# Input products of a recurrence in four pieces, with matmuls without a reader in its other gaps

### Which function is being tuned?

```python
# graph layer: layernorm(x) @ e_weight, divided by the row sums of the graph, mixed over positions
agg = einsum('blu,blm->bmu', beta / norm, graph)
def step(h, x):                       # 256 steps, each for all 32 sequences
    h = tanh(x @ Wx + h @ Wh + b)
    return h, h
_, ys = scan(step, h0, swapaxes(agg, 0, 1))
x = x + swapaxes(ys, 0, 1)
# attention layer: keys and values are weighted sums of 16 table rows per head and position
kv_scores, indices = product_keys(layernorm(x))
k = einsum('bnhk,bnhkd->bnhd', kv_scores, keys_table[ind])
v = einsum('bnhk,bnhkd->bnhd', kv_scores, values_table[ind])
x = x + causal_attention(q, k, v) @ Wo
```

### What does the change do?

The product with Wx for the next block is split over columns into four products of 128 columns, behind steps 1 to 4 of a block; only the first carries the start flag of the bank. Behind every other step of the first 128, and of 72 of the later ones (the 24 before the first tile and two stretches of 24 in it), TensorE multiplies the identity by itself into bank 5, 128 columns, and nobody reads the result. The product for block 9 stays whole.

```diff
--- before.py
+++ after.py
@@ -50,6 +50,7 @@
 STEPS_START, STEPS_LN = 2, 2
 STEPS_BEFORE = 24
 STEPS_CHUNK = 6
+PIECES = 4
 
 
 HG = H - 1
@@ -733,10 +734,17 @@
             turn(NG // GROUPS - 1, last=True)
 
 
-            def input_product(bank_no, block):
-                nc.tensor.matmul(z_ps[bank_no][:, :], wx_sb[:, :],
-                                 h_all[:, bass.ds(block * STEPS, STEPS), :].rearrange("p t b -> p (t b)"),
-                                 start=True, stop=True)
+            def input_product(bank_no, block, piece=None):
+
+                first, count = (0, STEPS) if piece is None else (piece * STEPS // PIECES, STEPS // PIECES)
+                nc.tensor.matmul(z_ps[bank_no][:, B * first:B * (first + count)], wx_sb[:, :],
+                                 h_all[:, bass.ds(block * STEPS + first, count), :].rearrange("p t b -> p (t b)"),
+                                 start=(first == 0), stop=True, skip_group_check=True)
+
+            def keep_busy():
+
+                nc.tensor.matmul(bank[5][:, 0:128], ident[:, :], ident[:, :], start=True, stop=True,
+                                 skip_group_check=True)
 
             pe.wait_ge(agg_ready, NG + 2)
             input_product(0, 0)
@@ -748,13 +756,14 @@
                         nc.tensor.matmul(z_ps[k][:, B * s:B * s + B], wh_sb[:, :],
                                          h_ring[:, (k * STEPS + s - 1) % (2 * STEPS), :],
                                          start=False, stop=True, skip_group_check=True).then_inc(z_done, 1)
-                        if s == 1:
-
-                            input_product(1 - k, i * 2 + (k + 1))
+                        if 1 <= s <= PIECES:
+                            input_product(1 - k, i * 2 + (k + 1), s - 1)
+                        else:
+                            keep_busy()
 
             later_steps = iter(range(L // 2, L))
 
-            def recur(count):
+            def recur(count, busy=False):
 
                 for t in itertools.islice(later_steps, count):
                     b, s = divmod(t, STEPS)
@@ -762,8 +771,10 @@
                     nc.tensor.matmul(z_ps[b % 2][:, B * s:B * s + B], wh_sb[:, :],
                                      h_ring[:, 2 * STEPS - 1, :] if t == L // 2 else h_all[:, t - 1, :],
                                      start=False, stop=True, skip_group_check=True).then_inc(z_done, 1)
-                    if s == 1 and BLOCKS // 2 < b < BLOCKS - 1:
-                        input_product((b + 1) % 2, b + 1)
+                    if 1 <= s <= PIECES and BLOCKS // 2 < b < BLOCKS - 1:
+                        input_product((b + 1) % 2, b + 1, s - 1)
+                    elif busy:
+                        keep_busy()
 
             pe.wait_ge(weights_landed, 7 * 16)
             pe.wait_ge(setup, 2)
@@ -932,7 +943,7 @@
                         pe.wait_ge(*turned)
                         pe.sem_inc(gate, 1)
                     if kind == "r":
-                        recur(number(step))
+                        recur(number(step), True)
                     elif kind == "g":
                         turn_group(dn, c, number(step), at)
                     elif kind == "M":
@@ -981,7 +992,7 @@
             recur(STEPS - STEPS_START - STEPS_LN)
             pe.wait_ge(fill_ready, STAGED_FIRST + 2)
             input_product(1, BLOCKS // 2 + 1)
-            recur(STEPS_BEFORE)
+            recur(STEPS_BEFORE, True)
             tile(0, 0, None, None, (0, 1), FIRST_STEPS[0], FIRST_PLACE, FIRST_SEQ, first=True)
             with pe.Fori(0, B - 1) as n:
                 tile(n, 1, n, (n, 0), (n + 1, 0), PE_STEPS[1], PLACE[1], SEQ)
```

### Where does the old version spend its time?

How to read it: one execution, slowest core, us unless ns; L and a number is a source line. 1 busy time by engine, 2 the same in 40 slices (tenths; PEclk the granted TensorE clock), 3 DMA queues, 4 the chain that set the end, 5 groups by cost and what they waited for, 6 DMA issues and landing times.

```text
span 9479.9 us, 195566 instructions
## 1 busy us (share of the span) xinstructions
PE 8121.4 (86%) x50335; PEld 7137.7 (75%) x50335; DVE 7273.3 (77%) x30090; ACT 6114.9 (65%) x18725; POOL 6809.7 (72%) x7198
## 2 busy tenths in 40 slices
PE   6678888888888888888888888888888888888888
PEld 4577777777777777777777777777777777777777
DVE  2478778778778778778778778778778778778776
ACT  3356666666666666666666666666666666666665
POOL 0577777777777777777777777777777777777776
PEclk7689999999999999999999999999999999999999
DMA  2266667666666666666666667666666666667666
GB/s 64 81 196 224 227 215 232 223 219 226 230 214 229 227 220 222 225 216 229 224 219 227 223 219 230 228 214 229 225 219 228 224 217 228 225 218 230 225 219 206
DMA packets 668602, 2036.55 MB, mean 215 GB/s; under 512 B 150128, under 2 KB 177136, under 8 KB 667376
## 3 DMA queue, kind: packets, MB, share of 16 engines
q1 hardware_dynamic: 317968, 1074.93, 32.7%
q0 software_dynamic: 344832, 942.08, 32.4%
q10 hardware_dynamic: 4576, 5.44, 0.2%
HBM read 2017.66 MB, written 4.19 MB: 213 GB/s over the span
## 4 chain that ended last, share of the span: by engine, by line
DVE 32%; POOL 26%; issue 17%; PE 11%; ACT 8%; DMA 5%; ACTq 0%; DVEq 0%; POOLq 0%
POOL G L420 26%; DVE x_all L1172 8%; DMA G<-in_key_value_rows,idx 5%; DVE bank L1148 4%; PE bank L910 3%; ACT x_all L609 2%; DVE rowf L1302 2%; DVE hot L1297 2%; DVE hot L1290 2%; DVE spare L1185 2%; ACT diag L545 2%; PE bank L788 1%; PE bank L792 1%; DVE S L1181 1%; DVE S L1191 1%
## 5 line engine op out<-in xcount | busy, mean ns | idle before, releaser
L420 POOL DMA_INDIRECT G<-in_key_value_rows,idx x7184 | 6807.8, 948 | 2637.3 <-issue 2432.2
L910 PE MATMUL bank<-x_all 128*128 128x256 f32 x16128 | 3840.5, 386 | 74.7 <-ACT x_all L617 67.1
L910 PEld LDWEIGHTS bank<-x_all 128*128 128x128 f32 x16128 | 2993.4, 193 | 502.5 <-issue 142.8
L609 ACT ACTIVATE x_all<-x_all,e 128x128 f32<-128x128 f32 x8064 | 2542.9, 391 | 1052.6 <-DVE x_all L1172 1049.6
L1172 DVE SCALAR_TENSOR_TENSOR x_all<-counts,thr,bank 128x128 f32<-128x128 f32 x8064 | 2192.5, 340 | 153.5 <-ACT x_all L617 138.4
L617 ACT ACTIVATE x_all<-bank 128x512 f32<-128x512 f32 x2016 | 1180.4, 589 | 576.3 <-PE bank L896 404.8
L788 PE MATMUL bank<-diag,G 128*128 128x128 f32 x7168 | 1484.1, 291 | 18.3 <-ACT diag L545 8.7
L792 PE MATMUL bank<-G,diag 128*128 128x128 f32 x7168 | 1463.0, 288 | 0.0
L1148 DVE SCALAR_TENSOR_TENSOR bank<-G,w,bank 128x256 f32<-128x256 f32 x2925 | 1227.0, 482 | 259.6 <-DMA G<-in_key_value_rows,idx 232.3
L896 PE MATMUL bank<-ident,x_all 128*128 128x128 f32 x8064 | 1249.6, 284 | 199.8 <-ACT x_all L609 164.0
L896 PEld LDWEIGHTS bank<-ident,x_all 128*128 128x128 f32 x8064 | 981.7, 146 | 357.9 <-issue 216.8
(11 more groups left out here) (155 smaller groups left out, 8281.1 us busy)
## 6 DMA issues: line engine op xcount, KB each, us to landing
x_all<-in_dense_rows SPq DMA_DIRECT2D x2016, 512.0 KB
G<-in_key_value_rows,idx POOLq DMA_INDIRECT x7184
G<-in_adj SPq DMA_DIRECT2D x32, 256.0 KB, 2.9
x_t<-in_x SPq DMA_DIRECT2D x64, 64.0 KB
out_x<-y SPq DMA_DIRECT2D x64, 64.0 KB, 3.5
keys_bd<-in_pk_keys_t ACTq DMA_DIRECT2D x4, 128.0 KB, 2.9
wqpk_sb<-in_L_ffn_Wq_pk ACTq DMA_DIRECT2D x1, 512.0 KB, 4.4
wq_sb<-in_L_ffn_Wq ACTq DMA_DIRECT2D x1, 512.0 KB, 5.1
```

Of the source, the lines that this page charges most:

```text
L420: pool.indirect_dma_start(G[:, slot * ROWS + s, :], None, kv, bass.IndirectOffsetOnAxis(idx[:, c, col:col + 1], 0)).then_inc(landed[slot], 16)
L609: last = nc.scalar.activation(masked[:, g % W_RING, i, :], masked[:, g % W_RING, i, :], ACT.Copy, scale=e1[:, c, b:b + 1])
L910: last = nc.tensor.matmul(dense_ps, maskedT[:, g % 2, i, :], t_ring[:, g % T_RING, i, :], start=(g == 0 and i == 0), stop=(g == NGROUPS - ...
```

### How fast was the old version?

| what | value |
|---|---|
| time before, median of 3 | 9515.72 us (9508.24 to 9522.21) |
| the profiled execution's own time | 9482.58 us |
| its span | 9479.9 us |
| TensorE matmul busy | 8121.4 us (86%) |
| VectorE busy | 7273.3 us (77%) |
| GpSimd busy | 6809.7 us (72%) |
| ScalarE busy | 6114.9 us (65%) |
| mean granted TensorE clock | 0.937 of full speed |

### Did it help?

New time over old: 0.9978, so close to no change.

The changed kernel took 9496.04 us in the median of 19 runs (9481.09 to 9504.40), the kernel before 9517.25 us beside it (9495.58 to 9525.47). The ratio is 0.9978, 95% interval 0.9972 to 0.9985: 21 us faster, 14 to 27 by the interval.

A forecast was written before the change was run, and what follows sets the result against it. The prediction took the 256 recurrent steps as a serial chain of product with Wh, tanh, next product, with nothing beside it. Its terms summed as 9515.7 - 9.0 - 5.6 + 2.5 = 9503.6, about 9503 us, range 9450 to 9516.

The forecast's parts named there:

- Eight whole products in the first half: First half of the recurrence: splitting each whole input product saves its step 1.12 us, 8 x 1.12 = 9.0 us.
- A 128-column product per step hides in the wait: Recurrent steps at the low clock: a step with a 128-column product in its gap still takes 1.01 us.
- One filler per step leaves the clock low: Recurrent steps: they start at the low clock, and one 128-column product more per step is expected to leave them there.
- the rival forecast: Fillers hold 2.4 GHz: 128 steps save 29 us, 72 later ones up to 17, some 9455 us; three in ten.
- About five whole products at the low clock in the second half: Second half of the recurrence: splitting about five input products that ran at the low clock saves 5.6 us.
- 2.5 us lost again: Around a whole input product, one dense stretch that lifts the clock may be lost: 11 x 0.23 = 2.5 us back.
- 3.1 us of gain in the second half: Second half of the recurrence: 5.6 us saved by splitting, with 2.5 us given back for a lost clock rise.
- The sum: Whole kernel: 9515.7 - 9.0 - 5.6 + 2.5 = 9503.6, about 9503 us.
- The other side: Fillers' weight loads delay the next step by 0.2 us in some 200 steps, near 9541 us; slower had chance 0.05.

### Why the forecast came out inside its range, and which steps failed

The forecast was 9503 us, 12 us under the time before, in a range of 9450 to 9516 us. Measured were 9496.04 us, 21 us under it. The range reached from no gain to 66 us, so the time falling inside it says little about the single steps.

The main cause of the gain is the split of the input product into four pieces, and not the fillers, the products that nobody reads, one per step. Before, a 512-column input product of 2.06 us lay between two steps of the recurrence, at the low clock, and made that step 2.13 us long instead of 1.01 us. As four 128-column products it lies in gaps in which TensorE waits for the tanh anyway. With the split alone the kernel took 0.9969 of the time before (0.9957 to 0.9981), with the fillers alone 0.9996 (0.9987 to 1.0005).

- **Eight whole products in the first half, each lengthening its step by 1.12 us, 9.0 us in all.** Right: the first 128 steps took 139.9 us before, 130.9 us after.
- **A 128-column product per step hides in the wait and costs nothing.** Right in the first half: a step with a piece or a filler takes 1.01 us, as one without. It failed at two later steps, where a filler stood ahead of other products: 3.29 us instead of 2.75 us, and 4.89 instead of 4.36, 1.1 us in all. With the pieces and no fillers these steps took 2.75 and 4.36 us.
- **One filler per step leaves the clock low.** Right for the changed kernel, and it was the step on which the size hung. TensorE was busy 129.17 of 131.00 us in the first half and the granted clock was 0.50 throughout. It is the same from a full-clock start: with 14 products ahead of the first step the clock was 1.00, four steps took 0.78 us each, and then it fell to 0.50 and stayed. The 29 us that the fillers would have saved in the first half at 2.4 GHz, the rival forecast, did not come for this reason. With a second filler per step and the same start the clock stayed at 1.00, the first half took 102.9 us, and the kernel 0.9947 of the time before.
- **About five whole products at the low clock in the second half, 5.6 us.** Too small. All six that were split had lengthened their step: by 1.12 us at four of them, 1.28 us at the fifth, and 0.64, 1.67 and 2.10 us at the sixth in three traces of the code before, 7.2 us in the mean.
- **2.5 us lost again, because without the whole product the clock would not rise in the first tile's first sums.** This step failed. The clock rose there in all five traces with the split (0.75 at 328 to 330 us and 1.00 from 330 us in the changed kernel's own). When it rises differs between traces: with the whole product the 16 steps there took 16.9, 16.9 and 21.2 us, and 21.7 us with the fillers alone; with the split 18.0 and 19.6 us, 19.0 us without the fillers, and 16.9 and 16.8 us in the two kernels started at the full clock. The changed kernel's own trace is 1.1 us slower there than the one behind the forecast, of which the filler makes 0.5 us, but the means, 19.2 us with the whole product and 18.1 us with the split, show no loss.
- **3.1 us of gain in the second half, the sum of the last two.** The second half took 163.6, 166.5 and 169.6 us before and 159.9 and 158.8 us after: 166.6 less 159.4 is 7.2 us in the mean. The six products give 7.2 us, the two delays by fillers take 1.1 us, and the rest, some 1 us, is argued to be the clock's timing and not shown.
- **The sum.** 9.0 and 7.2 make 16.2 us in the recurrence. The first store came 417.3, 421.6 and 425.4 us after the first tanh before, 407.0 and 404.4 us with the change, 15.7 us less in the mean. The two kernels cut to 3 sequences differ by 15.2 us, with ranges that don't touch.
- **The other side,** a delay of each step by the fillers' weight loads, 0.2 us in some 200 steps, did not happen: with fillers alone the first 128 steps took 139.8 us, as before. No run shows a delay of that size; the two of 0.5 us above are all that came.

What stays open: the full kernels differ by 21 us, the parts up to the first store by 15 to 16. The difference lies inside the interval of 14 to 27 us. The loop behind, whose code was not edited, took 8958 and 8962 us from first to last store in two traces of the kernel before, 8980 us in the one after, and 8961 us with the split alone. So the traces show no gain there, but they spread by as much as the whole gain and can't exclude one of 5 us. The kernel before, timed a second time as new, gave 0.9994 (0.9985 to 1.0003), which leaves room for it too.

### What carries over to other kernels?

In a serial chain between engines, cut independent work into pieces that fit the waits of the chain: the piece that fits is free, the whole that doesn't lengthens the chain by its overhang (here 1.12 us each time). A busy share near 100% is no sign of the full TensorE clock (here 129.17 of 131.00 us at 0.50): look at the granted clock of the stretch, and test from both a low and a full start whether a filler lifts or holds it. Leave the filler out behind the last step ahead of other work of the engine, which it would push back (here 0.5 us each time). Where the clock changes inside a stretch, take several traces before sizing a term of a microsecond or two from it.

### What did the runs show of the hardware?

With short matmuls and weight loads in a chain, TensorE can be shown as busy for 129.17 of 131.00 us and be granted 1.2 GHz all the time. In the first 128 steps one 128-column product beside each 32-column step neither lifted the clock nor held it: from 2.4 GHz it fell within about 3 us of the second step (106.80 us), ahead of 110 us. Two of them held 2.4 GHz for 103 us. Where the whole product stayed ahead of such steps, the clock rose in the later half three times for about five steps (0.79 in the mean of 317 to 321 us) and fell back. At 2.4 GHz a step with two fillers took 0.78 to 0.79 us, no longer than one with a single filler in the four steps that ran at that clock.

The Trainium skill, in "TensorE: Matmul & The Clock Gate", Part 1, says that the throttled state is the default and that activity releases it. The traces agree with the direction: after the dense sums at 326 to 330 us the clock rose from 0.50 to 1.00. But being busy in the profile's sense was not enough here: 129.17 of 131.00 us did not release it.
